# One-hots of single tiles by comparison with a staged scalar in an out-degree count

## The edit

ScalarE copies the low and the high parts of a group's edges to a small f32 tile at a fixed address. VectorE compares the lane row with one scalar per partition, one instruction for each one-hot of each tile: 16 instructions per group in place of two. All matmuls of all groups add to one PSUM bank, between a first and a last matmul of zeros, and VectorE copies that bank to `deg` once at the end; the add for each group goes, and so do the two casts ahead of the loop.

```diff
@@ -347,49 +347,64 @@
         def sb(name, shape, dt=F32):
             return ctx.enter_context(nc.sbuf_tensor(name, shape, dt))
 
-        low, high = sb("low1", [P, 2, G, P], BF16), sb("high1", [P, 2, G, NPT], BF16)
-        low_t, high_t = sb("low_t", [P, z.tiles], BF16), sb("high_t", [P, z.tiles], BF16)
-        ps = [ctx.enter_context(nc.psum_tensor(f"ps_deg{i}", [P, NPT], F32)) for i in range(2)]
+        bits = sb("bits1", [P, 2, 2, G])
+        low, high, none = sb("low1", [P, 2, G, P], BF16), sb("high1", [P, 2, G, NPT], BF16), sb("none1", [P, P], BF16)
+        ps = ctx.enter_context(nc.psum_tensor("ps_deg", [P, NPT], F32))
         hot_ready = [ctx.semaphore(f"hot_ready{i}") for i in range(2)]
         summed = [ctx.semaphore(f"summed{i}") for i in range(2)]
-        added, cast = ctx.semaphore("hist_added"), ctx.semaphore("hist_cast")
+        staged = [ctx.semaphore(f"bits_staged{i}") for i in range(2)]
+        cleared, counted, kept = ctx.semaphore("hist_cleared"), ctx.semaphore("hist_counted"), ctx.semaphore("hist_kept")
         block = ctx.enter_context(nc.Block())
+
+        @block.scalar
+        def _(act):
+            for par in range(2):
+                act.sem_inc(hot_ready[par], 1)
+
+            def run(f):
+                a = f(0)
+                act.wait_ge(hot_ready[a.par], a.rnd + 1)
+                nc.scalar.copy(bits[:, a.par, 0, :], cols(m.src_lo, a.no * G, G))
+                nc.scalar.copy(bits[:, a.par, 1, :], cols(m.src_hi, a.no * G, G)).then_inc(staged[a.par], 1)
+
+            pipeline(act, z.groups, 0, run)
 
         @block.vector
         def _(v):
-            nc.vector.tensor_copy(low_t[:, :], m.src_lo[:, :]).then_inc(cast, 1)
-            nc.vector.tensor_copy(high_t[:, :], m.src_hi[:, :]).then_inc(cast, 1)
-            nc.vector.memset(m.deg[:, :, :], 0.0).then_inc(added, 1)
-            v.wait_ge(cast, 2)
+            nc.vector.memset(none[:, :], 0.0).then_inc(cleared, 1)
+            nc.vector.memset(m.deg[:, :, :], 0.0).then_inc(kept, 1)
 
             def run(f):
-                if a := f(1):
-                    v.wait_ge(summed[a.par], a.rnd + 1)
-                    lanes = lambda n: m.lane_bf[:, 0:n].unsqueeze(1).to_broadcast([P, G, n])
-                    nc.vector.tensor_tensor(low[:, a.par, :, :], lanes(P), bc(cols(low_t, a.no * G, G), P), ALU.is_equal)
-                    nc.vector.tensor_tensor(high[:, a.par, :, :], lanes(NPT), bc(cols(high_t, a.no * G, G), NPT), ALU.is_equal).then_inc(hot_ready[a.par], 1)
-                if g := f(0):
-                    v.wait_ge(summed[g.par], g.rnd + 2)
-                    v.wait_ge(added, g.no + 1)
-                    nc.vector.tensor_tensor(m.deg[:, 0, :], m.deg[:, 0, :], ps[g.par][:, :], ALU.add).then_inc(added, 1)
-
-            pipeline(v, z.groups, 1, run)
-            v.wait_ge(added, z.groups + 1)
+                a = f(0)
+                v.wait_ge(staged[a.par], a.rnd + 1)
+                v.wait_ge(summed[a.par], a.rnd + 1)
+                for k in range(G):
+                    nc.vector.tensor_scalar(low[:, a.par, k, :], m.lane_bf[:, :], bits[:, a.par, 0, k:k + 1], None, ALU.is_equal)
+                    last = nc.vector.tensor_scalar(high[:, a.par, k, :], m.lane_bf[:, 0:NPT], bits[:, a.par, 1, k:k + 1], None, ALU.is_equal)
+                last.then_inc(hot_ready[a.par], 1)
+
+            pipeline(v, z.groups, 0, run)
+            v.wait_ge(counted, 1)
+            v.wait_ge(kept, 1)
+            nc.vector.tensor_copy(m.deg[:, 0, :], ps[:, :]).then_inc(kept, 1)
+            v.wait_ge(kept, 2)
 
         @block.tensor
         def _(pe):
+            pe.wait_ge(cleared, 1)
             for par in range(2):
                 pe.sem_inc(summed[par], 1)
+            nc.tensor.matmul(ps[:, :], none[:, :], none[:, 0:NPT], start=True, stop=False)
 
             def run(f):
                 g = f(0)
-
-                pe.wait_ge(hot_ready[g.par], g.rnd + 1)
+                pe.wait_ge(hot_ready[g.par], g.rnd + 2)
                 for k in range(G):
-                    last = nc.tensor.matmul(ps[g.par][:, :], low[:, g.par, k, :], high[:, g.par, k, :], start=(k == 0), stop=(k == G - 1))
+                    last = nc.tensor.matmul(ps[:, :], low[:, g.par, k, :], high[:, g.par, k, :], start=False, stop=False)
                 last.then_inc(summed[g.par], 1)
 
             pipeline(pe, z.groups, 0, run)
+            nc.tensor.matmul(ps[:, :], none[:, :], none[:, 0:NPT], start=False, stop=True).then_inc(counted, 1)
 
 
 def inverse_roots(nc, z, m, which):
```

## The computation

```python
ones = jnp.ones_like(src, dtype=jnp.float32)
out_deg = jnp.clip(jax.ops.segment_sum(ones, src, num_segments=n), 1.0)   # n = 12500, 212500 edges
h = feature * (out_deg ** (-0.5))[:, None]
```

## Where the time went without the edit

| what | value |
| --- | --- |
| time, median of 3 runs | 13843.25 us (13826.24 to 13859.29) |
| the profiled execution | 13825.56 us, span 13823.4 us |
| VectorE busy in the span | 6914.0 us (50%) |
| VectorE busy from 95 to 605 us | 492.45 of 510 us |
| TensorE matmul busy from 95 to 605 us | 188.29 us |
| ScalarE busy from 95 to 605 us | 1.57 us |
| granted TensorE clock, 95 to 605 us | 0.52 of full speed |
| one write of `low`, all eight tiles | 1214 ns, 208 times |
| one write of `high`, all eight tiles | 980 ns, 208 times |
| one add to `deg` | 248 ns, 208 times |

### One profiled run, no edit

One profiled execution on the slowest core, in us unless ns is written; L12 is line 12 of the kernel. 1 busy time (PEld: TensorE's weight loads), 2 busy tenths in 40 slices (PEclk: granted clock), 3 DMA queues, 4 the chain that ended last, 5 costly groups with the idle time before them and its releaser, 6 DMA issues. The chain is left out here.

```text
span 13823.4 us, 189880 instructions
## 1 busy us (share of the span) xinstructions
PE 8239.2 (60%) x45334; PEld 6397.6 (46%) x45335; DVE 6914.0 (50%) x21070; ACT 3512.1 (25%) x7145; POOL 8321.6 (60%) x8580
## 2 busy tenths in 40 slices
PE   2289999983333333222222455578878777877886
PEld 2266666663333333111111333356666655666665
DVE  8844444452222224222222666765555556777776
ACT  0000000020000002000000000156666655666665
POOL 0066766757777776777776000167777745777774
PEclk6565555565555556555555555577787777788777
DMA  1111111131111114333333433332222222222222
GB/s 40 40 48 48 48 47 48 48 86 52 52 52 52 52 52 130 105 105 105 105 105 88 102 114 114 116 87 70 70 70 71 70 54 66 70 71 70 70 70 70
DMA packets 605461, 1013.15 MB, mean 73 GB/s; under 512 B 208521, under 2 KB 393351, under 8 KB 605237
## 3 DMA queue, kind: packets, MB, share of 16 engines
q0 software_dynamic: 280224, 595.14, 16.8%
q1 hardware_dynamic: 311942, 410.37, 9.8%
q10 hardware_dynamic: 13200, 6.56, 0.2%
HBM read 834.39 MB, written 183.40 MB: 74 GB/s over the span
## 5 line engine op out<-in xcount | busy, mean ns | idle before, releaser
L596 POOL DMA_INDIRECT e_rows<-table,e_idx x4992 | 4829.5, 967 | 2422.1 <-issue 1535.6
L596 POOL DMA_INDIRECT c_rows<-table,c_idx x3328 | 3263.1, 980 | 1288.8 <-issue 1047.2
L564 PE MATMUL e_ps<-e_hot,e_rows 128*128 128x64 f32 x6656 | 1783.2, 414 | 1403.3 <-DMA e_rows<-table,e_idx 1371.3
L564 PEld LDWEIGHTS e_ps<-e_hot,e_rows 128*128 128x128 f32 x6656 | 1480.0, 306 | 1723.2 <-issue 1675.9
L589 DVE TENSOR_TENSOR acc<-acc,e_ps 4x64 f32 (+1 forms) x2496 | 532.4, 213 | 2954.0 <-PEq L660 2376.8
L1891 PEld LDWEIGHTS c_ps<-c_w,c_act_t 128*128 128x128 f32 x6656 | 1269.7, 293 | 836.5 <-issue 465.6
L1891 PE MATMUL c_ps<-c_w,c_act_t 128*128 128x128 f32 x6656 | 1375.9, 391 | 415.7 <-DVE c_act_t L1786 415.2
L626 ACT COPY e_idx<-src_idx 128x8 int32 x416 | 82.0, 197 | 4370.8 <-PEq L660 4299.3
L1884 PE MATMUL c_ps<-c_attr_t,c_w 50*128 50x512 f32 x1664 | 943.3, 692 | 392.1 <-ACT c_attr_t L1942 284.5
L1965 DVE TENSOR_TENSOR c_filt<-c_ps,c_b 128x512 f32<-128x512 f32 x832 | 536.3, 686 | 996.1 <-DMA c_rows<-table,c_idx 978.6
L536 DVE TENSOR_SCALAR c_hot<-lane,loc,w 128x64 f32<-128x64 f32 x3328 | 804.9, 335 | 433.8 <-issue 433.8
(11 more groups left out here) (327 smaller groups left out, 12815.1 us busy)
## 6 DMA issues: line engine op xcount, KB each, us to landing
stash<-e_rows SPq DMA_DIRECT2D x208, 528.0 KB, 2.9
e_rows<-stash SPq DMA_DIRECT2D x208, 528.0 KB, 3.6
c_attr<-in_edge_attr SPq DMA_DIRECT2D x414, 200.0 KB
e_rows<-table,e_idx POOLq DMA_INDIRECT x4992
c_rows<-table,c_idx POOLq DMA_INDIRECT x3328
e_loc_t<-loc_rows SPq DMA_DIRECT2D x208, 128.0 KB, 2.5
n_x<-x SPq DMA_DIRECT2D x75, 256.0 KB, 3.5
x<-n_out POOLq DMA_DIRECT2D x75, 256.0 KB, 3.1
```

Of the source, the lines that this page charges most:

```text
L564: nc.tensor.matmul(out[:, at:at + SLOTS], left(k), hot[:, g.par, k, 0:SLOTS], start=self.apart or k % QUAD == 0, stop=self.apart or k % QU ...
L596: pool.indirect_dma_start(out=out[:, g.par, k, :], out_offset=None, in_=table[:, :], in_offset=bass.IndirectOffsetOnAxis(ap=idx[:, g.par, ...
```

## Expected

VectorE was taken to bound the count stage: eight pairs at 2.55 us plus 0.05 us for the loop's turn, 2.60 against 2.20 us per group, 208 x 0.40 = 83 us more, casts 2 us back: 13,925 us, range 13,830 to 14,025.

## Measured

Change in run time: +0.42%.

The changed kernel takes 13896.93 us (median of 8 runs, 13873.33 to 13914.55) against 13839.19 us before (median of 8): ratio 1.0042, 95% interval 1.0031 to 1.0053, or 43 to 73 us more. The profiled execution took 13886.43 us, span 13884.3 us.

The account below looks back on a forecast made before the run.

Parts of the forecast that it names:

- VectorE sets the stage: Count stage: only VectorE's time per group counts, 2.20 us before; TensorE's matmuls and ScalarE's copies stay off the path.
- The price of a narrow comparison: Count stage, VectorE: a pair of narrow comparisons takes about 0.32 us, 0.13 + 0.04 and 0.13 + 0.03.
- the faster streaming does not make up for a fixed share paid 16 times instead of twice: Count stage, VectorE: 16 narrow comparisons cost more than two wide ones, a group taking 2.60 us against 2.20.
- The loop's turn: Count stage, where the loop turns round: an estimated 0.05 us more per group, since short instructions hide it less.
- The two casts: Casts ahead of the count loop: dropping them gives back 2 us.
- The other side: Count stage: staging removes the run-time address cost; 0.19 us per pair, 1.55 us per group, 13,710 us; faster: chance 0.14.

## Looking back

### Why the prediction was right

The main cause: 16 narrow comparisons take VectorE 2.535 us per group of eight tiles where two wide ones take 2.04 us, because each of the 16 pays a start of about 0.07 us and 0.06 us for its scalar before its columns count. With 208 groups that is 103 us more; 35 us come back from the add that the single bank makes needless. The traces give 69 us for the groups and 68 us for the whole stage, and the time rose by 58 us (43 to 73).

**VectorE sets the stage.** The forecast was that only VectorE's time per group counts, and that TensorE and ScalarE's copies stay off the path. Right. TensorE's burst of eight matmuls stayed at 0.85 us and its wait for the one-hots grew from 1.36 to 1.69 us. ScalarE's copies cost VectorE 1.5 us in all, at the start of the stage.

**The price of a narrow comparison, read from the f32 comparisons of the next stage.** Right, within a few ns. The forecast was 0.32 us per pair, made of a start, about 0.055 us for a scalar from memory and a quarter to a third of a nanosecond per column. The pair took 0.317 us, by the distances between starts. The start and the scalar together were forecast at 0.13 us and came out at 0.13 us. Rounding helped the rest: the terms as written, 0.13 + 0.04 + 0.13 + 0.03, add up to 0.33 us, and 0.32 is what they give with a quarter of a nanosecond per column. With constants in place of the scalars (13721.02 us) the starts moved from 0.158 to 0.098 us apart, so a scalar costs 0.06 us; with half the columns (13852.69 us) a pair took 0.028 us less, so a column costs 0.25 ns. A start of 0.07 us is what is left, if the three add up. The price was reached by taking differences between start times in the timeline: by durations, 245 and 241 ns, 16 comparisons would come to 3.9 us, since each overlaps the next.

The section "The TRN2 errata — SBUF-src ops pay a fixed extra latency per instruction" of "VectorE: DVE Perf Modes" in the Trainium skill gives 58 cycles at 0.96 GHz for an instruction plus its columns over the mode's factor, and says that many small tiles pay the fixed part once each. For the mean of 114 columns at factor 4 that is an estimated 0.090 us; the trace has 0.098 us with a constant, and the measurement decides.

**Why the two wide ones are still cheaper.** The forecast was that the faster streaming does not make up for a fixed share paid 16 times instead of twice. Right. The wide ones stream slowly: 1214 ns for 1,024 columns and 980 ns for 800 is 234 ns for 224 columns, 1.04 ns per column, four times the 0.25 ns of the narrow ones. The gain of 0.8 ns on 1,824 columns per group is about 1.4 us; 14 more starts and 16 scalars at 0.07 and 0.06 us take about 1.9 us. The difference, 0.5 us, agrees with the 0.495 us that the runs show.

The section "What auto-detection actually checks" of "VectorE: DVE Perf Modes" in the Trainium skill wants every tensor to be 16-bit with step 1 or -1 for the doubled rate that a two-source instruction can reach; the broadcast part has step 0 along the columns. The trace agrees in that the wide comparisons take 1.04 ns per column, four times what the narrow ones take; no run here changed the step alone.

**The loop's turn.** Wrong, but small. An estimated 0.05 us per group was added where the loop turns round, as short instructions would hide it less. There was no such gap: the narrow comparisons follow each other without a break, and 2.535 us is 16 times 0.158 us. Of the 83 us that the forecast gave the groups, 10 us are this term, about 3 us come from 2.55 us in place of 2.535 us, and about 1 us from 2.20 us in place of 2.205 us; the traces have 69 us. The 69 us lie inside the interval of the measured 43 to 73 us.

**The two casts.** Wrong, but smaller still. Dropping them was to give back 2 us. They do take 1.97 us in the trace of before (128.75 to 130.72 us), but in the changed kernel VectorE waits 1.49 us at the same place for ScalarE's first table load and copies. The first comparison starts 1.92 us behind VectorE's first instruction of the stage in place of 2.20 us, so about 0.3 us came back.

**The other side.** The strongest way to a faster kernel was that a run-time address makes the f32 comparisons dear and the staging removes that, so that a pair takes 0.19 us and the kernel 13,710 us. It does not hold: with the scalars read from the full tables at run-time addresses and ScalarE left out, a group took the same 2.535 us, and the time was 13903.66 us, ratio 1.0059 (1.0043 to 1.0076).

**The two parts of the change.** The forecast did not weigh them apart. With the single bank alone and the wide comparisons kept, the kernel took 13781.06 us, ratio 0.9967 (0.9954 to 0.9979): that part is a gain, and the comparisons cost more than it gives.

### What to carry to other kernels

Price short VectorE instructions by the distance between their starts in the timeline, with the start, each scalar from memory and the columns as separate terms; splitting a wide instruction pays only if the faster columns of one piece save more than its start and its scalar, here 0.13 us, which at 0.8 ns saved per column needs pieces of more than about 160 columns, an estimate from these figures that no run tried. Time the parts of a change apart: here a gain of 35 us was joined to a loss of 103 us. An add that the summing bank can do by itself is worth taking off the engine that sets the pace.

### What the runs showed of the hardware

The scalar from memory was the second largest share of a short comparison, 0.06 us of 0.158 us, and cost the same from a fixed and from a run-time address (2.535 us for 16 comparisons with either). ScalarE loaded its table in every pass of the loop for a plain copy, 104 loads of 1283 ns; at 2.535 us per group it cost nothing beyond a wait of 1.49 us at the start of the stage, but it held VectorE up for 0.27 us in every second group once the comparisons had constants and took 1.57 us.
